# Preparing the first two images of a vision tower inside the setup, with the setup's vector work reordered

**Profile.** The page is one execution under the profiler, slowest core; times in us unless marked ns, Lnnn a source line. Parts: engine busy times, 40 slices in busy tenths (PEclk is TensorE's granted clock), DMA queues, the critical chain, the costliest instruction groups (busy, mean ns, idle before and its releaser), DMA issues. The chain is left out here.

```text
span 1623.8 us, 32944 instructions
## 1 busy us (share of the span) xinstructions
PE 1372.5 (85%) x12125; PEld 1070.7 (66%) x12125; DVE 1069.5 (66%) x2947; ACT 893.4 (55%) x1594; POOL 420.6 (26%) x370
## 2 busy tenths in 40 slices
PE   2399999999999999999995813347999999999996
PEld 1256666666666666666663713236999999999996
DVE  3246666666666666666655297785777778777773
ACT  0177677677677676776662215434545555555552
POOL 0002212212112122122111000003545555555453
PEclk9599999999999999999997555577999999999998
DMA  3433434424434334244101331004656556565552
GB/s 119 132 90 98 129 86 109 128 74 122 112 82 130 103 91 129 80 115 128 50 31 36 109 82 1 1 0 129 182 144 188 146 181 183 144 191 163 164 157 25
DMA packets 128702, 177.27 MB, mean 109 GB/s; under 512 B 19966, under 2 KB 116996, under 8 KB 124484
## 3 DMA queue, kind: packets, MB, share of 16 engines
q1 hardware_dynamic: 111172, 154.38, 31.2%
q0 software_dynamic: 17408, 21.25, 7.7%
HBM read 134.17 MB, written 41.41 MB: 108 GB/s over the span
## 5 line engine op out<-in xcount | busy, mean ns | idle before, releaser
L621 ACT ACTIVATE at<-ps_s 128x1024 f32<-128x1024 f32 x256 | 248.8, 1027 | 42.2 <-PE ps_s L500 42.2
L197 PE MATMUL ps_s<-xet,whi 128*128 128x322 f32 x640 | 206.8, 323 | 18.0 <-issue 11.0
L1773 POOL DMA_INDIRECT out_rows<-ye,slot_token x96 | 151.3, 1576 | 227.4 <-ACT ye L1631 217.8
L198 PE MATMUL ps_s<-xet,wlo 128*128 128x322 f32 x640 | 201.0, 314 | 0.0
L199 PE MATMUL ps_s<-xet,whi 128*128 128x322 f32 x640 | 199.6, 312 | 0.0
L1600 ACT ACTIVATE sg<-ps_s 128x322 f32<-128x322 f32 x160 | 70.6, 441 | 170.5 <-PE ps_s L199 134.5
L1695 DVE TENSOR_TENSOR wlo<-raw,whi 128x640 fp32r<-128x640 f32 x192 | 156.9, 818 | 1.3 <-ACT whi L1610 1.3
L500 PE MATMUL ps_s<-q,k 32*128 32x256 f32 x2048 | 146.6, 400 | 4.6 <-ACT at L621 1.4
L197 PEld LDWEIGHTS ps_s<-xet,whi 128*128 128x128 f32 x640 | 122.3, 191 | 26.1 <-issue 26.1
L197 PE MATMUL ps_av<-whi,hs 128*128 128x256 f32 (+1 forms) x480 | 135.2, 282 | 2.9 <-DVE wlo L1695 2.9
L516 PE MATMUL ps_av<-at,uv 128*16 128x257 f32 x2048 | 136.0, 383 | 0.3 <-ACT at L679 0.3
(11 more groups left out here) (355 smaller groups left out, 3365.1 us busy)
## 6 DMA issues: line engine op xcount, KB each, us to landing
raw<-in_wexp SPq DMA_DIRECT2D x32, 1280.0 KB, 6.2
halo<-gray_dram SPq DMA_DIRECT2D x96, 288.0 KB
xb<-in_x SPq DMA_DIRECT2D x64, 384.0 KB, 4.7
raw<-in_wexp SPq DMA_DIRECT2D x32, 640.0 KB
gray_dram<-g SPq DMA_DIRECT2D x32, 256.0 KB, 3.1
out_rows<-h SPq DMA_DIRECT2D x64, 128.0 KB, 6.5
token_rows<-xf SPq DMA_DIRECT2D x64, 128.0 KB, 3.7
pre_dram<-pre SPq DMA_DIRECT2D x32, 128.0 KB, 4.8
```

Source lines behind the costliest of these rows:

```text
L197: nc.tensor.matmul(o, lh, rh, start=first, stop=False)
L198: nc.tensor.matmul(o, ll, rh, start=False, stop=False)
L621: nc.scalar.activation(at[:, t, 2 * i:2 * i + 2, :, 0:R].rearrange("p j k q -> p (j k) q"), ps_s[i][:, :, :, :].rearrange("p j k q -> p (j ...
L1773: nc.gpsimd.indirect_dma_start(out=out, out_offset=bass.IndirectOffsetOnAxis(ap=slot_token[0:w, 3 * m + st:3 * m + st + 1], axis=0), in_=y ...
```

**Starting point.**

| what | value |
|---|---|
| median of 3 runs | 1625.69 us (1624.49 to 1627.42) |
| profiled execution | 1625.85 us, span 1623.8 us |
| TensorE matmul busy | 1372.5 us (85% of the span) |
| VectorE, ScalarE busy | 1069.5 us, 893.4 us (66%, 55%) |
| TensorE busy from 37 to 54 us | 0.00 us |
| TensorE busy from 54 to 70 us | 4.69 us, granted clock 0.60 to 0.62 |
| TensorE busy from 112 to 134 us | 21.26 us, granted clock 1.00 |

**Task.**

```python
def _L0_tok_ref(x, scharr):
    gray = jnp.einsum('bchw,c->bhw', x, w)[:, None]          # w = (0.2989, 0.587, 0.114)
    edges = jax.lax.conv_general_dilated(gray, scharr, window_strides=(1, 1), padding='SAME', ...)
    abs_edges = jnp.sqrt(jnp.square(edges))
    return abs_edges.sum(axis=1) / 2
...
h = _L0_tok_ref(x, L0_tok_scharr)
h = jnp.concatenate([jnp.broadcast_to(cls_tok, ...), h], axis=1)
h = h + _L0_attn_ref(_layernorm(h), W1, b1, W2, b2, gamma, beta)
h = h + _L0_ffn_ref(_layernorm(h), r1_w, r1_b, r2_w, w_up, w_down, a_up, a_down)
```

**Change tried.** The buffers `xb` and `g`, the semaphores of gray and halo, and the functions that load, gray and spread an image are moved ahead of the setup. The setup now runs them for images 0 and 1 (`AHEAD = 2`) and issues the load of image 2; the image block skips these steps for images below `AHEAD`. The semaphore of the halos becomes one per ring slot. In the setup, VectorE clears `zeros` before it waits for the weights, copies the turned class token (`clst`) ahead of the splitting of the weights, and has the gray work in between; TensorE's wait for `clst` changes its count. The zeroing of `gray_dram` is issued before the other two fills, which now go out between the two images.

```diff
+        AHEAD = 2
+        def load_x(sp, m): ...
+        def store_gray(sp, m): ...
+        def load_halo(sp, m): ...
+        def gray_red(act, m): ...
+        def gray_green(dve, m): ...
+        def gray_blue(dve, m): ...
...
             def _(sp):
                 for o, i in loads:
                     sp.dma_start(o, i).then_inc(loaded, 16)
-                sp.wait_ge(su_dve, 3)
-
+                load_x(sp, 0)
+                sp.wait_ge(zero_set, 1)
+                sp.dma_start(gray_dram.rearrange("(p n) -> p n", p=P), zeros[:, :]).then_inc(zeroed, 16)
+                sp.wait_ge(su_pool, 1)
+                sp.dma_start(r1st[0:6, :], r1s).then_inc(r1s_loaded, 16)
+                sp.wait_ge(zeroed, 16)
+                store_gray(sp, 0)
+                load_x(sp, 1)
+                load_halo(sp, 0)
                 sp.dma_start(token_rows[NTOK:NTOK + SLOTS, :].rearrange("(n p) w -> p n w", p=P), fill[:, :, :]).then_inc(filled, 16)
                 sp.dma_start(out[NTOK:NTOK + SLOTS, :].rearrange("(n p) w -> p n w", p=P), fill[:, :, 0:D]).then_inc(filled, 16)
-                sp.dma_start(gray_dram.rearrange("(p n) -> p n", p=P), zeros[:, :]).then_inc(filled, 16)
-                sp.wait_ge(filled, 48)
-                sp.wait_ge(su_pool, 1)
-                sp.dma_start(r1st[0:6, :], r1s).then_inc(r1s_loaded, 16)
+                store_gray(sp, 1)
+                load_x(sp, 2)
+                load_halo(sp, 1)
+                sp.wait_ge(filled, 32)
                 sp.wait_ge(r1s_loaded, 16)
...
+                nc.vector.memset(zeros[:, :], 0.0).then_inc(zero_set, 1)
                 dve.wait_ge(loaded, 16 * len(loads))
-
-                nc.vector.memset(zeros[:, :], 0.0)
                 link(nc.vector.bn_stats(bn["z"][:, 0, :], clsf))
...
                 link(last)
+                dve.wait_ge(su_pe, 1)
+                link(nc.vector.tensor_copy(clst, ps_f[0][:, 0:256].rearrange("p (k n) -> p k n", k=2)))
+                gray_green(dve, 0)
+                gray_blue(dve, 0)
                 nc.vector.tensor_copy(w2s[:, 0, :, :], w2g)
...
                 link(nc.vector.tensor_tensor(r1ws[:, 1, :, :], r1f, r1ws[:, 0, :, :].bitcast(f32), ALU.subtract))
-                dve.wait_ge(su_pe, 1)
-                link(nc.vector.tensor_copy(clst, ps_f[0][:, 0:256].rearrange("p (k n) -> p k n", k=2)))
+                gray_green(dve, 1)
+                gray_blue(dve, 1)
                 dve.wait_ge(su_pe, 3)
...
-                pe.wait_ge(su_dve, 12)
+                pe.wait_ge(su_dve, 7)
...
             def _(act):
+                gray_red(act, 0)
                 act.wait_ge(su_pe, 2)
...
+                gray_red(act, 1)
                 act.wait_ge(su_dve, 13)
...
-                    pe.wait_ge(halo_loaded, 48 * (m + 1))
+                    pe.wait_ge(halo_loaded[m % 2], 48 * (m // 2 + 1))
...
+        def grayed(m):
+            return has(m) and m >= AHEAD
```

More of the change, by code:

```diff
@@ L199, in mm3, with load_x, store_gray, load_halo @@
             return nc.tensor.matmul(o, lh, rl, start=False, stop=last)
+        xb = s1("xb", [P, 2, C3, D])
+        g = s1("g", [P, 2, D])
+        x_loaded, gray_a, gray_sum, gray_out = (sem(n) for n in ("x_loaded", "gray_a", "gray_sum", "gray_out"))
+        halo_loaded = [sem(f"halo_loaded{i}") for i in range(2)]
+        AHEAD = 2
+        def load_x(sp, m):
+            wait(sp, gray_sum, 2 * m)
+            for hf in range(2):
+                sp.dma_start(xb[:, hf, :, :], x[bass.ds(m, 1), :, hf * 128:hf * 128 + 128, :].rearrange(
+                    "o c p w -> p (o c) w")).then_inc(x_loaded, 16)
+        def store_gray(sp, m):
+            sp.wait_ge(gray_sum, 2 * m + 2)
+            sp.dma_start(bass.AP(gray_dram.tensor, (m % 2) * GSZ + GW + 1, [[GW, P], [P * GW, 2], [1, R]]), g[:, :, :]).then_inc(gray_out, 16)
+        def load_halo(sp, m):
+            sp.wait_ge(gray_out, 16 * (m + 1))
+            for dx in range(3):
+                sp.dma_start(halo[m % 2][HB * dx:HB * dx + HB, :, :],
+                             bass.AP(gray_dram.tensor, (m % 2) * GSZ + dx, [[GW, HB], [32 * GW, 8], [1, R]])).then_inc(halo_loaded[m % 2], 16)
+        def gray_red(act, m):
+            act.wait_ge(x_loaded, 32 * (m + 1))
+            wait(act, gray_out, 16 * m)
+            nc.scalar.activation(g[:, :, :], xb[:, :, 0, :], mybir.ActivationFunctionType.Copy,
+                                 scale=float(np.float32(GRAY[0]) / 2)).then_inc(gray_a, 1)
+        def gray_green(dve, m):
+            dve.wait_ge(gray_a, m + 1)
+            nc.vector.scalar_tensor_tensor(g[:, :, :], xb[:, :, 1, :], float(np.float32(GRAY[1]) / 2), g[:, :, :],
+                                           ALU.mult, ALU.add).then_inc(gray_sum, 1)
+        def gray_blue(dve, m):
+            dve.wait_ge(gray_sum, 2 * m + 1)
+            nc.vector.scalar_tensor_tensor(g[:, :, :], xb[:, :, 2, :], float(np.float32(GRAY[2]) / 2), g[:, :, :],
+                                           ALU.mult, ALU.add).then_inc(gray_sum, 1)
         staging = ExitStack()
@@ L220, in build @@
         fill = zeros[:, 0:3 * ROW].rearrange("p (n w) -> p n w", w=ROW)
-        loaded, r1s_loaded, filled = sem("loaded"), sem("r1s_loaded"), sem("filled")
+        loaded, r1s_loaded, zeroed, filled, zero_set = (sem(n) for n in ("loaded", "r1s_loaded", "zeroed", "filled", "zero_set"))
         su_dve, su_act, su_pool, su_pe = sem("su_dve"), sem("su_act"), sem("su_pool"), sem("su_pe")
@@ L354, in build @@
         staging.close()
-        xb = s1("xb", [P, 2, C3, D])
-        g = s1("g", [P, 2, D])
         edge = s1("edge", [P, 2, 2, D])
@@ L379, in build @@
         pre = s1("pre", [P, R])
-        x_loaded, gray_a, gray_sum, gray_out = (sem(n) for n in ("x_loaded", "gray_a", "gray_sum", "gray_out"))
-        halo_loaded, conv_done, abs_done, h0_done, h0b_done = (sem(n) for n in ("halo_loaded", "conv_done", "abs_done", "h0_done", "h0b_done"))
+        conv_done, abs_done, h0_done, h0b_done = (sem(n) for n in ("conv_done", "abs_done", "h0_done", "h0b_done"))
         stat_a, ve_a, rs_a, xn_done, xt_ps, xt_hi, xt_done = (sem(n) for n in ("stat_a", "ve_a", "rs_a", "xn_done", "xt_ps", "xt_hi", "xt_done"))
@@ L680, in body @@
                                          ps_av[1][:, 320:448].rearrange("p (a e x) -> p e a x", a=2, e=8)[:, 0:2, :, :], ACT.Copy).then_inc(clt_out, 1)
[L681 to L685, removed]
+                if grayed(gm):
+                    gray_red(act, gm)
                 if has(b):
@@ L785, in body @@
                     norm_stats(y, "z", bnz, stat_z, ve_z, LN_EPS * S * S, d)
[L786 to L789, removed]
+                if grayed(gm):
+                    gray_green(dve, gm)
                 if has(d):
@@ L793, in body @@
                     normalise(z, y, "z", z_done)
[L794 to L797, removed]
+                if grayed(gm):
+                    gray_blue(dve, gm)
                 if has(d):
@@ L882, in _ @@
         def _(sp):
[L883 to L887, removed]
             def body(n, r):
                 a, b, c, d, e, gm = n + 2, n + 1, n, n - 1, n - 2, n + 3
[L891 to L899, removed]
+                if grayed(gm):
+                    store_gray(sp, gm)
+                if grayed(gm + 1) and gm + 1 > AHEAD:
+                    load_x(sp, gm + 1)
                 if has(e):
@@ L902, in body @@
                     sp.dma_start(pre_dram[bass.ds(e, 1), :, :].rearrange("o p t -> (o p) t"), pre[:, :]).then_inc(pre_out, 16)
[L903 to L907, removed]
+                if grayed(gm):
+                    load_halo(sp, gm)
                 if has(d):
```

**Predicted.** A chain of transfers was taken to bound the image block's start. First convolution at 33.5 us, the second 9.84 us later, at 43.3 instead of 70.40 us: a gain of 27 us, giving 1599 us, range 1592 to 1609 us.

**Outcome.** Change in run time: -1.7%.

The changed kernel takes 1598.61 us (median of 4 runs, 1595.68 to 1599.82) against 1625.99 us before (median of 4, 1624.49 to 1627.42): the ratio is 0.9829, with a 95% interval of 0.9812 to 0.9846. That is 27.4 us less.

The account below looks back on a forecast made before the run.

Parts of the forecast that it names:

- All later images together wait for no halo: Image block: the two first waits, 19.19 + 6.14, make the whole 25.3 us; time saved at 70.40 us moves everything behind.
- The setup's own chain gets shorter by moving the class token's copy ahead of the splitting: Setup: copy moves from 21.43 to about 15.6 us, so the last vector work ends at about 30.7 instead of 36.55 us.
- The setup's end at 33 us, the first convolution at 33.5 us: Start of image block: SyncE must issue the second halo first, about 28.5 us plus some; first convolution was 54.42 us before.
- The strongest way to slower, each of 32 steps disturbed by one us: Steady steps: changed buffers and denser start cost one us more each, eating the gain, 1631 us; chance of slower 0.03.

**Why the prediction was right.**

The main cause: in the old kernel TensorE waited at the start of the image block for the transfers of the first two images, 19.19 us and then 6.14 us, and the change carries these transfers out while the setup computes. The image-1 convolution begins at 43.11 us instead of 70.40 us, 27.3 us earlier, and the whole kernel takes 27.4 us less (1598.61 against 1625.99 us). The forecast was 1599 us. The image work carries most of it: with it alone, and the vector work in its old order, the kernel took 1602.88 us, 22.4 us less than the 1625.31 us before the change measured beside it; the new vector order alone gave 6.2 us.

- **"All later images together wait for no halo", so what is saved at the second image's convolution moves everything behind it.** Right. If so, the time less the start of that convolution must be the same in every kernel. It is, within 0.9 us, less than the times of one kernel differ from run to run (2 to 4 us). The starts are from one profiled execution of each kernel, the times are medians:

| kernel | image 1's convolution, us | time, us | time less start |
|---|---|---|---|
| before | 70.40 | 1625.99 | 1555.6 |
| new vector order, no image work in the setup | 63.39 | 1619.08 | 1555.7 |
| image work in the setup, old vector order | 46.91 | 1602.88 | 1556.0 |
| new order, only image 0 in the setup | 46.75 | 1602.77 | 1556.0 |
| the whole change | 43.11 | 1598.61 | 1555.5 |
| the whole change, fills ahead of the images (one run) | 41.45 | 1596.61 | 1555.2 |

- **Where the 27.3 us come from.** Before, 17.37 us passed from the issue of image 0's load to the first convolution (37.05 to 54.42 us); now none pass behind the setup. The image block begins 3.56 us earlier (33.49 instead of 37.05 us). And image 1 follows image 0 after 9.62 us instead of 15.98, 6.36 us less, because its halo has landed. 17.37 + 3.56 + 6.36 gives 27.29 us. Leaving only the second image out of the setup brought 5.75 us of waiting back, at 1602.77 us; leaving both out brought 19.81 and 6.01 us back, at 1619.08 us.
- **The setup's own chain gets shorter by moving the class token's copy ahead of the splitting.** Right, and needed beside the image work: with the copy back in its old place the setup ended at 36.85 instead of 32.94 us, and the kernel took 1602.88 us. The vector engine's end was forecast at about 30.7 us and came at 31.42: in its program order it waits 1.68 us for image 1's red part and then does two operations of 0.69 us, and the products' sums stand behind them. Without image 1 in the setup it ended at 30.63 us.
- **The setup's end at 33 us, the first convolution at 33.5 us.** They came at 32.94 and 33.49 us, and not the vector engine but SyncE ended the setup, as the prediction had it. But that they fit so closely is luck. The prediction worked the second halo's issue out to about 28.5 us (image 1's load at 17.5 us, 9.64 us to its halo, 1.25 us of issuing, which add up to 28.4), let vector work, fills and shared transfers "add some", and put the end at 33 us without a sum for the rest. The runs give that rest, 4.5 us, as 0.6 us because the load went out at 18.08 us, 1.2 us from the load's issue to the gray store (7.75 instead of 6.57 us, nearly all of it the load itself: 5.56 instead of 4.46 us until ScalarE could start on it), and 2.8 us from the store to the halo (5.88 us against 3.07 us before, from 43.62 to 46.69 us). The vector work in front of image 1's gray added nothing: VectorE was free and waited 1.68 us for the red part.

  Of the 2.8 us, the two fills account for 1.7: with them issued between the two images, the DMA engines are busy all the time (share 1.00 from 20 to 31 us), and it took 5.88 us from the issue of the 256 KB store until its halo could be issued. With the fills issued ahead of the images instead, it took 4.17 us, and the first convolution began 1.67 us earlier. With no fills in flight the same step took 3.25 us (36.19 to 39.44 us, in the kernel with no image work in the setup). The Trainium skill, page "DMA: Bandwidth & Descriptors", section "Queues, rings and completion order", says that each DMA engine consumes the descriptors of a ring in ring order. A store that takes 5.88 us with the fills ahead of it in the queue and 3.25 us without them agrees with it, though transfers that merely share the DMA engines could give the same. The 4.17 us with the fills moved away show that they are not all of the delay; the first image's halo, probably still in flight then (it was issued 4.8 us before the store), is a candidate for the rest, which no run isolates.
- **The strongest way to slower, each of 32 steps disturbed by one us, did not happen.** From the start of image 1's convolution to that of the last convolution matmul there were 741.5 us before and 741.5 us after (70.40 to 811.9 and 43.11 to 784.6 us).

The profiled execution of the changed kernel is the fastest of its four, 30.2 us below the profiled one of before. The 2.9 us beyond the shift arise behind the last convolution; from there to the first load of the class-token block it took 80.6 us before and 79.1 us after, and in the other kernels 79.1 to 80.8 us, without regard to what they changed. So no cause in the change is claimed for it; the other half, further behind, is left open.

**What to carry to other kernels.**

Where a pipeline begins with a chain of transfers that nothing computes beside, look at the waits of that stage alone: if the first passes hold the whole sum (here 19.19 + 6.14 of 25.3 us), moving them under the setup saves them in full, as far as the setup does not grow. Then ask anew what ends the setup: here it changed from the vector engine to the issue of a transfer whose source was stored behind 0.8 MB of fills in the same queue, and moving the fills gave it back to the vector engine. Bulk transfers that nothing needs soon are best issued where no short transfer on the critical chain follows them closely; here that brought the first convolution forward by 1.67 us.

**What the runs showed of the hardware.**

- From the last work of the setup to the first work of the next block there was the same half microsecond in every kernel, whichever engine came last: 36.55 to 37.05 us before, 32.94 to 33.46 us after (the first weight load), 36.85 to 37.38, 30.63 to 31.16, 31.29 to 31.82 and 29.14 to 29.65 us in the others.
- The shorter pause did not bring the image block a faster clock. When the first convolution ran, the granted clock stood at 0.50, that is 1.2 GHz, in the old kernel (54 to 57 us) as in the new one (31 to 43 us), and it took 3.58 and 3.64 us. The pause right in front of it was 19.19 us in the old kernel and 3.39 us in the new one, but in both the clock had fallen before, inside the setup: in the old one at about 34 us, when TensorE had been idle since 30.72 us, in the new one between 27 and 28 us, when it had been idle since 24.61 us. Behind that, TensorE did 0.38 us of work in either kernel until the first convolution.
